# Recurrence kernel: the tanh of the cell in PSUM, x1 transposed at position 14, share products at 3 or 6 a step

## What was changed

The tanh of the cell (`tc`) is written to 32 columns of the bank `o_ps` that the output gate doesn't use, in place of an SBUF tile. The transposes of x1 move from position 1 of the block after to position 14 of the same block, and their copy into `acc` with them; GpSimd makes `xt` at position 5. The share products, four a step at positions 1 to 12 before, are three a step at positions 1 to 13, except six at positions 3, 7 and 11, where only one expert product stands. GpSimd's splits of x1 move by a position or two, and the waits follow.

```diff
--- before.py
+++ after.py
@@ -1197,6 +1197,8 @@
 CHUNK = 512
 STORES = 24
 GATE_STEPS = 11
+TURN_AT = 14
+SHARES = [0, 3, 3, 6, 3, 3, 3, 6, 3, 3, 3, 6, 3, 3, 0, 0]
 OWN, SPAN, APART = 3 * B, 9 * B, 4 * B
 HALF = D // 2
 
@@ -1255,7 +1257,7 @@
         share = s.sb("share", [P, 2, SB * B])
         now = s.sb("now", [P, 2, SB, GC, 2 * B], F16)
         f, o = s.sb("forget", [P, 2, 2 * B]), s.sb("out_gate", [P, 2, 2 * B])
-        tc, h = s.sb("tc", [P, 2, 2 * B]), s.sb("hidden", [P, 2, 2 * B])
+        h = s.sb("hidden", [P, 2, 2 * B])
         xt = s.sb("xt", [P, KD, SB, B])
         acc, pick = s.sb("acc3", [P, 2, D]), s.sb("pick", [P, 2, 8])
         logit, zexp, sig_p, sig_n, inv_n, low, cand = (
@@ -1282,6 +1284,7 @@
         block = ctx.enter_context(nc.Block())
 
         pre_i = i_ps[:, 384:384 + 2 * B]
+        tc = o_ps[:, 448:448 + 2 * 2 * B].rearrange("p (n x) -> p n x", n=2)
         cells = f_ps[:, 384:384 + 2 * PAIR].rearrange("p (n x) -> p n x", n=2)
 
         def gate_columns(bank, n):
@@ -1310,7 +1313,7 @@
 
         def share_step(n):
 
-            return 1 + n // 4
+            return next(i for i in range(SB) if n < sum(SHARES[:i + 1]))
 
         def x_of(sub):
 
@@ -1381,7 +1384,7 @@
                     else:
                         pe.wait_ge(share_done, GC * (sub - 1) + c + 1)
                         if c == 1 and sub > 1:
-                            pe.wait_ge(acc_init, sub)
+                            pe.wait_ge(gate_step, GATE_STEPS * (sub - 2) + 1)
                     if c == 0:
                         pe.wait_ge(xs_hi_done, sub + 1)
                 if c == 0 and n >= 4:
@@ -1398,7 +1401,7 @@
 
             def route(m, par):
                 n = 0
-                pe.wait_ge(acc_init, m + 1)
+                pe.wait_ge(acc_init, m + 2)
                 if m < SUBS - 1:
                     pe.wait_ge(share_done, GC * m + GC + 2)
                 for part, w in ((0, wrh), (1, wrh), (0, wrl)):
@@ -1409,7 +1412,10 @@
 
             def turn_x1(m):
                 pe.wait_ge(xt_done, m + 1)
-                pe.wait_ge(gate_step, GATE_STEPS * m + 1)
+                if m > 0:
+                    pe.wait_ge(gate_step, GATE_STEPS * (m - 1) + 1)
+                if m < SUBS - 1:
+                    pe.wait_ge(share_done, GC * m + GC + 2)
                 for k in range(KD):
                     mm = pe.transpose(rx_ps[:, k * P:(k + 1) * P], xt[:, k, :, :].rearrange("p t b -> p (t b)"),
                                       ident[:, :])
@@ -1434,8 +1440,8 @@
                     if isinstance(sub, int) and sub == 1:
                         pe.wait_ge(experts_in, 48)
                     route(m, par)
-                if routing and i == 1:
-                    turn_x1(m)
+                if i == TURN_AT and sub < SUBS:
+                    turn_x1(sub)
                 if routing:
                     expert_pair(m, par, i // 4, 2 * (i % 4), min(2 * (i % 4) + 2, 7))
                 if sharing:
@@ -1501,10 +1507,10 @@
             def side(u, par, i, routing, sharing):
                 sub = 2 * u + par
                 m = sub - 1
-                if routing and i == 1:
-                    act.wait_ge(xt_full, m + 1)
-                    act.wait_ge(out_sent[par], 16 * (u - 1 + par) + 16)
-                    act.copy(acc[:, par, :], rx_ps[:, 0:D]).then_inc(acc_init, 1)
+                if i == TURN_AT and sub < SUBS:
+                    act.wait_ge(xt_full, sub + 1)
+                    act.wait_ge(out_sent[1 - par], 16 * u + 16)
+                    act.copy(acc[:, 1 - par, :], rx_ps[:, 0:D]).then_inc(acc_init, 1)
                 if routing and i == 1:
                     act.wait_ge(gate_step, GATE_STEPS * m + 3)
                     act.activation(sig_p[:, :], zexp[:, :], ACT.Sigmoid).then_inc(sig_done, 1)
@@ -1581,16 +1587,14 @@
                     for c in range(GC):
                         if share_step(6 * c + 5) + 1 == i:
                             share_low(sub + 1, c, 1 - par)
-                if routing and i == 0:
-                    if not (isinstance(m, int) and m == 0):
-                        when(xt_full, m)
-                    pool.tensor_copy(xt[:, :, :, :], x_of(m)).then_inc(xt_done, 1)
-                if i == SB - 2 and sub < SUBS - 2:
+                if i == 5:
+                    if sub > 0:
+                        when(xt_full, sub)
+                    pool.tensor_copy(xt[:, :, :, :], x_of(sub)).then_inc(xt_done, 1)
+                if i == SB - 1 and sub < SUBS - 2:
                     split_high(sub + 2)
-                if i == SB - 1 and sub < SUBS - 2:
-                    split_low(sub + 2, 0)
-                if sharing and i == 1:
-                    split_low(sub + 1, 1)
+                if sharing and i < KD:
+                    split_low(sub + 1, i)
                 if sharing:
                     for c in range(GC):
                         if share_step(6 * c + 5) == i:
@@ -1610,9 +1614,7 @@
             pool.memset(rows[:, :], 0.0).then_inc(rows_clear, 1)
             when(share_full, GC)
             split_high(1)
-            split_low(1, 0)
             turns(pool, body)
-            jobs(SUBS, 0, 0, True, False)
 
         @block.vector
         def _(dve):
```

## What the kernel has to compute

```python
xW = jnp.einsum('ntd,dg->ntg', x, Wx) + b        # the "shares"
def step(carry, xw_t):                            # 512 times
    prev_h, prev_c = carry
    a = xw_t + prev_h @ Wh
    i = jax.nn.sigmoid(a[:, :Hdim])
    f = jax.nn.sigmoid(a[:, Hdim:2 * Hdim])
    o = jax.nn.sigmoid(a[:, 2 * Hdim:3 * Hdim])
    g = jnp.tanh(a[:, 3 * Hdim:])
    next_c = f * prev_c + i * g
    next_h = o * jnp.tanh(next_c)
    return ((next_h, next_c), next_h)
...
probs = jax.nn.softmax(hs @ router_w + router_b, axis=-1)
idx = jnp.argmax(probs, axis=-1)                  # one expert per row
gate = jnp.take_along_axis(probs, idx[:, None], axis=-1)
x = x + gate * (hs @ expert_w[idx] + expert_b[idx])
```

## The kernel as it stood

| what | value |
| --- | --- |
| time, median of 3 runs (lowest to highest) | 2690.46 us (2684.43 to 2690.46) |
| the profiled execution: time, span | 2681.38 us, 2679.5 us |
| mean granted TensorE clock | 0.994 of full speed |
| busy, share of the span | PE 98%, VectorE 68%, ScalarE 52%, GpSimd 24% |
| steps (instances of `hs<-out_gate,tc`, L1696) from 1700 us to the end | 494 |
| four share products at position 4 of a block, from the first's start (2112.32) to the next matmul's (2112.54) | 0.22 us |
| side work at that position, first expert product (2111.89) to the next step's first matmul (2112.54) | 0.65 us |

### Its profile

How to read it: one execution, slowest core, us unless ns; L and a number is a source line. 1 busy time by engine, 2 the same in 40 slices (tenths; PEclk the granted TensorE clock), 3 DMA queues, 4 the chain that set the end, 5 groups by cost and what they waited for, 6 DMA issues and landing times. The chain is left out here.

```text
span 2679.5 us, 95372 instructions
## 1 busy us (share of the span) xinstructions
PE 2624.9 (98%) x37206; PEld 2255.7 (84%) x37206; DVE 1834.5 (68%) x6080; ACT 1392.1 (52%) x4726; POOL 653.4 (24%) x1010
## 2 busy tenths in 40 slices
PE   7999999979999999999999998999999999999999
PEld 6888888858888888888888887888888888888887
DVE  6676677747666766677767675666667666666776
ACT  4555555535555555555555554444444444444443
POOL 0132244402221222222222222222222222222220
PEclk9999999989999999999999999999999999999999
DMA  5433344235555555555555553000000000000000
GB/s 185 136 130 126 126 147 155 90 131 195 175 177 164 194 173 177 163 195 174 172 161 198 178 172 119 6 8 8 8 8 8 8 10 8 8 8 8 8 8 11
DMA packets 129615, 277.12 MB, mean 103 GB/s; under 512 B 17958, under 2 KB 45862, under 8 KB 123144
## 3 DMA queue, kind: packets, MB, share of 16 engines
q1 hardware_dynamic: 124584, 253.27, 29.0%
q0 software_dynamic: 3584, 14.70, 1.4%
q10 hardware_dynamic: 1088, 4.19, 0.4%
HBM read 173.55 MB, written 98.57 MB: 102 GB/s over the span
## 5 line engine op out<-in xcount | busy, mean ns | idle before, releaser
L1060 POOL TENSOR_TENSOR prob<-prob,rinv 128x512 f32<-128x512 f32 x256 | 259.9, 1042 | 830.9 <-DVE rinv L1106 829.3
L1520 ACT ACTIVATE forget<-f_ps 128x16 f32<-128x16 f32 x512 | 94.3, 184 | 391.4 <-PE f_ps L1344 391.3
L996 ACT ACTIVATE prob<-prob,nmax 128x512 f32<-128x512 f32 x256 | 184.4, 721 | 164.8 <-DVE nmax L1098 164.8
L1113 DVE COPY dist<-dist_ps 128x320 f32<-128x320 f32 x256 | 124.9, 488 | 120.6 <-PE dist_ps L816 120.6
L1565 POOL TENSOR_TENSOR now<-share,now 128x128 f16<-128x128 f32 x248 | 106.5, 429 | 364.8 <-DVE hs L1700 215.4
L1344 PE MATMUL f_ps<-hs,whh 128*128 128x32 f16 x4096 | 180.1, 176 | 0.0
L1344 PE MATMUL g_ps<-hs,whh 128*128 128x32 f16 x4096 | 179.9, 176 | 0.0
L1344 PE MATMUL o_ps<-hs,whh 128*128 128x32 f16 x4096 | 179.9, 176 | 0.0
L1675 DVE SCALAR_TENSOR_TENSOR acc<-ffn_ps,pick,acc 128x128 f32<-128x128 f32 x512 | 173.9, 342 | 1.8 <-PE ffn_ps L1427 1.6
L1098 DVE CUSTOM_DVE_ANT_0 prob<-bank,prob 128x512 f32<-128x512 f32 x256 | 170.1, 684 | 2.1 <-DMA prob<-skew 1.5
L1427 PE MATMUL ffn_ps<-weh,hs 128*128 128x512 f16 x512 | 171.5, 378 | 0.0
(11 more groups left out here) (247 smaller groups left out, 8505.9 us busy)
## 6 DMA issues: line engine op xcount, KB each, us to landing
skew<-dist SPq DMA_DIRECT2D x256, 320.0 KB, 2.8
prob<-skew SPq DMA_DIRECT2D x256, 256.0 KB, 2.9
raw<-in_w_dram SPq DMA_DIRECT2D x46, 1024.0 KB, 5.2
part<-context SPq DMA_DIRECT2D x34, 1024.0 KB, 4.9
context<-split POOLq DMA_DIRECT2D x8, 1024.0 KB, 5.0
raw_w<-in_wqkvo_dram SPq DMA_DIRECT2D x5, 1024.0 KB, 7.5
x_raw<-in_xT_dram SPq DMA_DIRECT2D x9, 512.0 KB, 5.8
x<-in_xT_dram ACTq DMA_DIRECT2D x4, 1024.0 KB, 12.2
```

The costliest lines, as they stand in the source:

```text
L996: act.activation(prob[:, i, :], prob[:, i, :], ACT.Exp, scale=-1.0, bias=nmax[:, i:i + 1], accum_out=total[:, i:i + 1]).then_inc(exp_done, 1)
L1060: pool.tensor_tensor(prob[:, i, :], prob[:, i, :], rinv[:, i:i + 1].to_broadcast([P, L]), ALU.mult).then_inc(prob_done, 1)
L1113: dve.tensor_copy(dist[:, q, HALF_WIN:WIN], dist_ps[1][:, 0:HALF_WIN]).then_inc(dist_right, 1)
```

## On the chip

New time over old: 0.9915, so faster.

The changed kernel takes 2665.02 us (median of 4 runs, 2663.62 to 2666.04) beside 2688.19 us for the kernel before (4 runs): ratio 0.9915, 95% interval 0.9898 to 0.9932, so by the ratio 22.8 us less (18.3 to 27.4). The profiled execution has a span of 2661.8 us, at a granted clock of 0.993.

What follows compares the result with a forecast made beforehand. A four-engine loop was taken to bound the 512 dependent steps, side work fitting TensorE's wait. 2690.5 - 13.6 (position 1) - 0.5 (tail) - 13 (tanh) = 2663 us, range 2648 to 2679.

Steps and rivals of the forecast that it cites:

- Position 1: Recurrence, position 1 of each block: 0.52 us excess from copy wait and transposes goes, less 0.08 left; 13.6 us gain.
- What remains at position 14: Transposes meet an expert pair and no shares: 0.71 us of side work against 0.66, leaving about 0.08 us over.
- The tail: After the recurrence: the same wait for GpSimd's copy stands there and goes, about half a microsecond gained.
- The tanh: On the recurrence's loop: writing to PSUM saves ScalarE an estimated 25 ns a step, 13 us over 512 steps.
- The bound of about 18 us: Recurrence: the most the shorter tanh could gain before TensorE binds, at most about 18 us.
- TensorE's room: Recurrence: the loop shortens only if TensorE finishes its side work; three shares for four free about 0.055 us.
- The other side: Recurrence: tanh read from PSUM or written beside output gate's columns costs 50 ns a step, 2702 us; slower 0.02.

## Afterwards

### Why the prediction was right in its time and where a term was wrong

**The time.** 2663 us was forecast, faster, within 2648 to 2679; 2665.02 us was measured. That they lie 2 us apart is in part luck. The forecast took 27 us off a kernel before of 2690.46 us. The four runs of it have a median of 2688.19, the gain by the runs is 22.8 us, and the recurrence shows only 18.7. The direction held, and both gains were sized too high: 13.6 us for position 1 against 9.5, and 13 for the tanh against about 10. In the trace the chain of 512 steps fell from 1002.37 to 984.14 us. The main cause is two gains of like size: without the transposes in position 1, which put about 0.28 us into nearly each of 31 blocks, the chain is 9.5 us shorter (measured with the move alone, a kernel of 2677.2 us beside 2684.46 before), and the tanh written to PSUM takes 0.02 us out of every step where TensorE has room: with the tanh put back into SBUF alone the chain was 9.7 us longer and the time 2674.8 us.

**Position 1, mis-sized.** The prediction took 0.52 us of excess from one block, of which 0.25 was TensorE's wait for GpSimd's copy of x1, and multiplied it by 31, less 0.08 at the new place: 13.6 us. But a wait of that size is no feature of every block. TensorE idled 0.25 us for the copy in two blocks of 31 (steps of 2.47 us); why the copy was late in these two is not known. In 27 blocks the step at position 1 took 2.22 to 2.24 us, the 0.27 us of the transposes and at most some 0.04 of waiting. The last block (without shares) had 2.01, and one of 2.42 lay in block 1, in a stretch where the granted clock was 0.72 (1695 to 1700 us). What remains at position 14 was also over-priced, 0.03 to 0.04 us against 0.08; and 0.08 did not follow from the side work it was read from, 0.71 against 0.66 us, which differ by 0.05. The move alone shortened the chain by 9.5 us, of which some 0.6 are the lower clock in the execution before and not the move. The part of the mechanism that the transposes carry held; the wait of 0.25 us did not, as the block read for it did not stand for the others.

**The tail**, forecast at half a microsecond shorter because TensorE waits there for the copy too: it does, 0.50 us before the change, and from the last hidden-state product to the end it is 12.98 us before and 12.51 after.

**The tanh.** A gain of 25 ns at ScalarE's output was estimated from the 28 ns that separate a sigmoid with its input in SBUF (212 ns) from the tanh with its input in PSUM (184 ns), and 13 us of the sum came from it. That reading is loose: the two differ in size as well (128x8 and 128x16), the next sigmoid of the same form took 198 ns, and a price at the input says nothing by itself of one at the output. VectorE was taken to read PSUM at its SBUF price. Measured: 16 ns on ScalarE (184 to 168) and 4 ns on VectorE (175 to 171), 20 ns a step, about 10 us. So the sign was right, and the size came near, though no row gave it. The bound of about 18 us that was put on this gain had no working, and no run came near it. The Trainium skill, ScalarE: Activation LUTs, "Step-by-step: what each stage is for", says that ScalarE writes faster to PSUM than to SBUF; this trace agrees, with 168 against 184 ns.

**TensorE's room.** The prediction said that the loop can shorten only if TensorE is through with its side work, and that three shares in place of four free 0.055 us. The side work fell from 0.65 to 0.60 us. The rule holds, and is small: with four shares a step the nine positions that hold two expert and four share products took 1.93 us and the other ordinary ones 1.92, and going to three or six brought 1.8 us on the chain. Nine positions of 31 blocks at 0.01 us would be 2.8; two steps of block 1 in the profiled execution of the changed kernel, 2.37 and 2.34 us, hide about 0.9 of it. They lie in a stretch where the granted clock was 0.66 (1695 to 1700 us), while the kernel with four shares had 1.00 there. Without the shorter tanh the lighter shares bring nothing: with the tanh in SBUF and three or six shares every ordinary step stayed at 1.94 us.

**The other side.** That reading the tanh from PSUM, or writing it beside the output gate's columns, costs the loop 50 ns a step was the way to a slower kernel, 2702 us. Nothing of it is seen: the two products that read it became 4 ns shorter, and the output gate's sigmoid took 184 ns before and after.

**What the chain does not explain.** The runs give a gain of 22.8 us (18.3 to 27.4), and the recurrence of the two profiled executions explains 18.7. That lies within the interval, near its lower end. The part ahead of the recurrence is the same in all kernels, but its length varies: the first hidden-state product starts at 1664.17 us in the profiled execution before, 1665.14 after, and between 1663.12 and 1673.91 in those of the four experiments. The median of before was 2688.19 us in one set of runs and 2684.46 in another.

### What to carry to other kernels

In a loop of dependent short operations over several engines, each nanosecond of an operation on the loop counts once per step: 20 ns in 512 steps were 10 us, and they cost no more than another place for a tile of 32 columns. Side work that fills the wait of an engine has to be weighed anew after each gain on the loop, position by position, since the fullest position binds first. Before a wait seen in one block is multiplied by the number of blocks, read how often it occurs: here it stood in two blocks of 31. The view of one line gives idle times in one answer, but it counts weight loads and products apart and takes in the tail, so the step of each block is read beside it. And before two chains are subtracted, compare the granted clock of both, stretch by stretch: in one of the two chains 0.9 us at a lower clock hid a third of the 2.7 us that the lighter shares brought.

### What the runs showed of the hardware that was not expected

A VectorE product of 128x16 took 171 ns with one operand in PSUM and 175 with both in SBUF, and 164 against 168 with an fp32 output; a small gain where at best none was expected. In the kernels with the tanh in SBUF both had 175 and 168 ns, in all with it in PSUM 171 and 163 or 164. The Trainium skill, VectorE: DVE Perf Modes, "Specifications", says that VectorE sits closer to SBUF; the trace does not bear out that its reads from there are shorter, as the product with the tanh in PSUM took 4 ns less. No run had both operands in PSUM, so whether the read from PSUM is shorter, or reading from two places at once, stays open.
